# A graph layer over 12,500 nodes: the nodes' layers in groups of 4 tiles with two buffers each and another order, and the second step's matches ahead of the first table

### What is the reference?

```python
def gnn(x, src, edge_attr, u, W1, b1, W2, b2):   # x 12500x64, 212500 edges of 32 features
    seg_sum = segment_sum(edge_attr, src, 12500)
    seg_max = segment_max(edge_attr, src, 12500)
    cnt = segment_sum(ones, src, 12500)
    seg_mean = seg_sum / maximum(cnt, 1.0)
    seg_max = where(cnt > 0, seg_max, 0.0)
    h = concatenate([seg_sum, seg_max, seg_mean, u[0]], axis=1)
    h = relu(h @ W1 + b1)                        # 97 -> 128
    h = h @ W2 + b2                              # 128 -> 64
    y = x + h
    return (y - mean(y)) / sqrt(var(y) + 1e-5)   # over the 64 features
```

### Which lines change?

The last stage works on 25 groups, 24 of 4 tiles and one of 2. The turned features, the hidden layer and the bank of layer 2 have two buffers each. In a pass VectorE takes the means of group q, finishes group q-2 and takes the norms of group q-1. TensorE turns group q, then does layer 2 of group q-1, then layer 1 of group q. The functions `means`, `norms`, `finish` and the stores take the number of tiles and are otherwise as before; x + b2 is still added in chunks of 7 tiles. At the start, the second step's transposes, matches and their copies on ScalarE come ahead of the first step's places; the first step no longer makes them.

```diff
-    G = 7
-    GROUPS = NT // G
-    GP = GROUPS // 2
-    PIECES = ((0, 4), (4, G))
-
-    XB = GROUPS + 1
-    assert XB < CB0
-    assert GROUPS * G == NT and GROUPS % 2 == 0
+
+    G = 4
+    GROUPS = -(-NT // G)
+    GP = (GROUPS - 1) // 2
+    GLAST = NT - (GROUPS - 1) * G
+    assert GROUPS % 2 == 1 and GLAST >= 2
+
+    XG = 7
+    XB = NT // XG + 1
+    assert XB < CB0 and (XB - 1) * XG == NT
...
+        NH, NY, NP = 2 * G * 3 * F, 2 * G * D, 2 * G * P
         h = flat[:, 0:NH].rearrange("p (a g f) -> p a g f", a=2, g=G)
         y = flat[:, NH:NH + NY].rearrange("p (a g f) -> p a g f", a=2, g=G)
-        hT = flat[0:3 * F, NH + NY:NH + NY + NP].rearrange("p (g n) -> p g n", g=G)
-        r1 = flat[:, NH + NY + NP:NH + NY + 2 * NP].rearrange("p (g n) -> p g n", g=G)
+        hT = flat[0:3 * F, NH + NY:NH + NY + NP].rearrange("p (a n) -> p a n", a=2)
+        r1 = flat[:, NH + NY + NP:NH + NY + 2 * NP].rearrange("p (a n) -> p a n", a=2)
         st = sb("st", [P, 2, G, 6], f32)
         mv = sb("mv", [P, 2, G, 2], f32)
...
         s_const = sem("s_const")
...
-                    finish(q - 3, (q - 3) % 2)
+                    means(q, q % 2, tiles_of(q))
                 if q >= 2:
-                    norms(q - 2, q % 2)
-            finish(GROUPS - 1, (GROUPS - 1) % 2)
+                    finish(q - 2, q % 2, tiles_of(q - 2))
+                if 1 <= q <= GROUPS:
+                    norms(q - 1, (q - 1) % 2, tiles_of(q - 1))
...
                     s = J * i + j
-                    more = not (last and j == J - 1)
                     opens = first and j == 0
-                    if opens:
-                        places(s, j, 0, opens)
+                    more = not (last and j == J - 1) and not opens
                     if more:
-                        transposes(s + 1, (j + 1) % J, opens)
-                    if not opens:
-                        places(s, j, 0)
+                        transposes(s + 1, (j + 1) % J, False)
+                    places(s, j, 0, opens)
                     places(s, j, 1, opens)
                     if more:
                         matches(s + 1, (j + 1) % J, False)
...
             transposes(0, 0, True)
             matches(0, 0, True)
+            transposes(1, 1, True)
             seed(0)
             clear(pN)
+            matches(1, 1, False)
 
...
 
-            def turn(q, b, first):
+            def turn(q, b, n, first=False):
 
                 t.wait_ge(s_mean, q + 1)
-                for c, (k0, k1) in enumerate(PIECES):
-                    if not first:
-                        t.wait_ge(s_hTc, 2 * q - 1 + c)
-                    for k in range(k0, k1):
-                        last = nc.tensor.transpose(pF[0:3 * F, c, (k - k0) * P:(k - k0 + 1) * P], h[:, b, k, :], idf[:])
-                    last.then_inc(s_hT, 1)
-
-            def layer1(q, first):
-                for c, (k0, k1) in enumerate(PIECES):
-                    t.wait_ge(s_hTc, 2 * q + c + 1)
-                    if not first:
-                        t.wait_ge(s_r1, 2 * q - 1 + c)
-                    mm(pF[:, 2 + c, 0:(k1 - k0) * P], w1[:], hT[:, k0:k1, :], start=True, stop=True).then_inc(s_l1, 1)
-
-            def layer2(q, first):
                 if not first:
-                    t.wait_ge(s_y, q)
-                for c, (k0, k1) in enumerate(PIECES):
-                    t.wait_ge(s_r1, 2 * q + c + 1)
-                    for k in range(k0, k1):
-                        last = mm(pC[:, k * D:(k + 1) * D], r1[:, k, :], w2[:], start=True, stop=True)
+                    t.wait_ge(s_hTc, q - 1)
+                for k in range(n):
+                    last = nc.tensor.transpose(pF[0:3 * F, b, k * P:(k + 1) * P], h[:, b, k, :], idf[:])
+                last.then_inc(s_hT, 1)
+
+            def layer1(q, b, n, first=False):
+                t.wait_ge(s_hTc, q + 1)
+                if not first:
+                    t.wait_ge(s_r1, q - 1)
+                mm(pF[:, 2 + b, 0:n * P], w1[:], hT[:, b, 0:n * P], start=True, stop=True).then_inc(s_l1, 1)
+
+            def layer2(q, b, n, first=False):
+                t.wait_ge(s_r1, q + 1)
+                if not first:
+                    t.wait_ge(s_y, q - 1)
+                for k in range(n):
+                    last = mm(pY[b][:, k * D:(k + 1) * D], r1[:, b, k * P:(k + 1) * P], w2[:], start=True, stop=True)
                 last.then_inc(s_l2, 1)
 
 
-            turn(0, 0, True)
-            layer1(0, True)
-            turn(1, 1, False)
-            layer2(0, True)
-            with t.Fori(0, GP - 1) as m:
-                layer1(2 * m + 1, False)
-                turn(2 * m + 2, 0, False)
-                layer2(2 * m + 1, False)
-                layer1(2 * m + 2, False)
-                turn(2 * m + 3, 1, False)
-                layer2(2 * m + 2, False)
-            layer1(GROUPS - 1, False)
-            layer2(GROUPS - 1, False)
+            turn(0, 0, G, True)
+            layer1(0, 0, G, True)
+            turn(1, 1, G, True)
+            layer2(0, 0, G, True)
+            layer1(1, 1, G, True)
+            turn(2, 0, G)
+            layer2(1, 1, G, True)
+            layer1(2, 0, G)
+            with t.Fori(1, GP - 1) as m:
+                turn(2 * m + 1, 1, G)
+                layer2(2 * m, 0, G)
+                layer1(2 * m + 1, 1, G)
+                turn(2 * m + 2, 0, G)
+                layer2(2 * m + 1, 1, G)
+                layer1(2 * m + 2, 0, G)
+            turn(GROUPS - 2, 1, G)
+            layer2(GROUPS - 3, 0, G)
+            layer1(GROUPS - 2, 1, G)
+            turn(GROUPS - 1, 0, GLAST)
+            layer2(GROUPS - 2, 1, G)
+            layer1(GROUPS - 1, 0, GLAST)
+            layer2(GROUPS - 1, 0, GLAST)
...
-                    more = not (last and j == J - 1)
+                    more = not (last and j == J - 1) and not (first and j == 0)
                     if more:
                         copy_T(s + 1, (j + 1) % J, 0)
                     copy_table(K * s + 1, 1)
@@ -1100,7 +1109,7 @@
                     if more:
                         relu_matches(s + 1, (j + 1) % J)
                     copy_table(K * s + 3, 3)
-                    if more:
+                    if not (last and j == J - 1):
                         copy_table(K * s + 4, 0, seeded if j == J - 1 else 0)
                     if not (first and j == 0):
...
             relu_matches(0, 0)
+            copy_T(1, 1, 0)
             copy_table(0, 0, 1)
             a.wait_ge(s_node, 1)
             write_nodes(0, 0, 0)
+            copy_T(1, 1, 1)
+            relu_matches(1, 1)
             sort_round(0, first=True)
             with a.Fori(1, PR - 1) as i:
...
+                act(sd[:, b, 0:n], rs[:, b, 0:n], ACT.Sqrt).then_inc(s_sd, 1)
+
+            copy_h(0, 0, G, True)
+            relu(0, 0, G, True)
+            copy_h(1, 1, G, True)
+            relu(1, 1, G, True)
+            root(0, 0, G)
+            with a.Fori(1, GP) as m:
+                copy_h(2 * m, 0, G)
+                relu(2 * m, 0, G)
+                root(2 * m - 1, 1, G)
+                copy_h(2 * m + 1, 1, G)
+                relu(2 * m + 1, 1, G)
+                root(2 * m, 0, G)
+            copy_h(GROUPS - 1, 0, GLAST)
+            relu(GROUPS - 1, 0, GLAST)
+            root(GROUPS - 2, 1, G)
+            root(GROUPS - 1, 0, GLAST)
```

More of the change, by code:

```diff
@@ L184, in gnn_kernel @@
         flat = xs[:].rearrange("p a b c -> p (a b c)")
-        NH, NY, NP = 2 * G * 3 * F, 2 * G * D, G * P
+        NH, NY, NP = 2 * G * 3 * F, 2 * G * D, 2 * G * P
         h = flat[:, 0:NH].rearrange("p (a g f) -> p a g f", a=2, g=G)
         y = flat[:, NH:NH + NY].rearrange("p (a g f) -> p a g f", a=2, g=G)
-        hT = flat[0:3 * F, NH + NY:NH + NY + NP].rearrange("p (g n) -> p g n", g=G)
-        r1 = flat[:, NH + NY + NP:NH + NY + 2 * NP].rearrange("p (g n) -> p g n", g=G)
+        hT = flat[0:3 * F, NH + NY:NH + NY + NP].rearrange("p (a n) -> p a n", a=2)
+        r1 = flat[:, NH + NY + NP:NH + NY + 2 * NP].rearrange("p (a n) -> p a n", a=2)
         st = sb("st", [P, 2, G, 6], f32)
@@ L210, in gnn_kernel @@
         pF = banks[:, 4:8, :]
+        pY = [banks[:, b, 0:G * D] for b in range(2)]
         s_const = sem("s_const")
@@ L399, in store_group @@
                 sp.dma_start(out_t[:, bass.ds(g * G, G), :], y[:, b, :, :]).then_inc(s_out[b], 16)
-            with sp.Fori(0, GP - 1) as m:
+            with sp.Fori(0, GP) as m:
                 store_group(2 * m, 0)
                 store_group(2 * m + 1, 1)
-            store_group(GROUPS - 2, 0)
             sp.wait_ge(s_yn, GROUPS)
[L406 to L409, removed]
+            sp.dma_start(out_t[:, NT - GLAST:NT - 1, :], y[:, 0, 0:GLAST - 1, :]).then_inc(s_out[0], 16)
+            sp.dma_start(out[(NT - 1) * P:N, :], y[0:NLAST, 0, GLAST - 1, :]).then_inc(s_out[0], 16)
+            sp.wait_ge(s_out[0], 16 * (GP + 2))
+            sp.wait_ge(s_out[1], 16 * GP)
         @block.gpsimd
@@ L763, in _ @@
                 sort_round(i)
```

(70 more changed lines are left out.)

### Where does the old version spend its time?

How to read it: one execution, slowest core, us unless ns; L and a number is a source line. 1 busy time by engine, 2 the same in 40 slices (tenths; PEclk the granted TensorE clock), 3 DMA queues, 4 the chain that set the end, 5 groups by cost and what they waited for, 6 DMA issues and landing times.

```text
span 2512.2 us, 51590 instructions
## 1 busy us (share of the span) xinstructions
PE 1795.9 (71%) x12230; PEld 1445.1 (58%) x12438; DVE 1296.2 (52%) x6361; ACT 1190.9 (47%) x3818; POOL 1791.7 (71%) x1881
## 2 busy tenths in 40 slices
PE   7887778878887878777777888667667676620187
PEld 6765556666665766666666666556555555510065
DVE  9943333333344444444444456656565576349556
ACT  9954444444454454544545445445444454410022
POOL 1067777777777777777777777777777777777674
PEclk8777665565567576766676655766675676665555
DMA  2011111111111111111111131432344323336422
GB/s 73 0 23 26 27 26 26 27 26 27 26 26 27 26 27 26 27 26 26 27 26 27 26 99 26 131 103 81 106 131 130 94 64 96 95 125 258 172 45 50
DMA packets 300543, 152.62 MB, mean 61 GB/s; under 512 B 263595, under 2 KB 293478, under 8 KB 297158
## 3 DMA queue, kind: packets, MB, share of 16 engines
q1 hardware_dynamic: 240998, 117.43, 16.4%
q0 software_dynamic: 59488, 34.66, 6.3%
HBM read 65.97 MB, written 85.97 MB: 60 GB/s over the span
## 4 chain that ended last, share of the span: by engine, by line
POOL 46%; issue 26%; DVE 9%; PE 8%; DMA 7%; ACT 2%; POOLq 1%; DVEq 0%; ACTq 0%; SPq 0%
POOL sorted_rows L444 42%; DMA sorted_rows<-feat,pos 6%; DVE sc L673 4%; POOL sc L485 4%; DVE sc L527 2%; PE banks L955 2%; PE banks L948 2%; ACT table L1081 2%; PE banks L937 1%; DMA feat<-in_edge_attr 1%; PE banks L927 1%; PE banks L935 1%; POOLq L442 1%; PE banks L956 0%; DVE picked L628 0%
## 5 line engine op out<-in xcount | busy, mean ns | idle before, releaser
L444 POOL DMA_INDIRECT sorted_rows<-feat,pos x1657 | 1591.7, 961 | 509.6 <-issue 486.6
L955 PE MATMUL banks<-table,loTf 128*128 128x98 f32 x3328 | 987.4, 392 | 0.0
L628 DVE SCALAR_TENSOR_TENSOR picked<-banks,oh_hi 128x98 f32<-128x98 f32 x1660 | 332.4, 256 | 912.5 <-PE banks L956 906.9
L948 PE MATMUL banks<-oh_hi,oh_lo 128*128 128x98 bf16 x1664 | 451.3, 271 | 461.1 <-ACT table L1081 460.9
L955 PEld LDWEIGHTS banks<-table,loTf 128*128 128x128 f32 x3328 | 759.5, 281 | 0.1
L948 PEld LDWEIGHTS banks<-oh_hi,oh_lo 128*128 128x128 bf16 x1664 | 209.3, 126 | 688.3 <-ACT table L1081 684.5
L1081 ACT ACTIVATE table<-banks 128x98 f32<-128x98 f32 x1664 | 422.7, 254 | 155.5 <-PE banks L948 149.4
L956 PE MATMUL banks<-oh_hi,earlier 128*128 128x98 bf16 x1664 | 455.1, 273 | 0.0
L1072 ACT ACTIVATE earlier<-banks 128x512 bf16<-128x512 f32 x416 | 248.6, 598 | 379.8 <-PE banks L937 379.4
L1087 ACT ACTIVATE feat<-node 128x4 f32 (+1 forms) x416 | 86.3, 208 | 439.6 <-DMA sorted_rows<-feat,pos 439.3
L1068 ACT ACTIVATE loT<-banks 128x512 bf16<-128x512 bf16 x416 | 245.7, 591 | 82.8 <-PE banks L927 70.4
(11 more groups left out here) (150 smaller groups left out, 1266.0 us busy)
## 6 DMA issues: line engine op xcount, KB each, us to landing
scanned_rows<-sc SPq DMA_DIRECT2D x12, 4224.0 KB, 13.0
sorted_rows<-feat,pos POOLq DMA_INDIRECT x1661
feat<-in_edge_attr SPq DMA_DIRECT2D x415, 64.0 KB
xs<-sorted_rows SPq DMA_DIRECT2D x12, 2178.0 KB
out<-xs SPq DMA_DIRECT2D x13, 224.0 KB
scanned_rows<-sc SPq DMA_DIRECT2D x2, 1280.0 KB, 5.1
h<-scanned_rows,endi POOLq DMA_INDIRECT x98
sc<-scanned_rows,endi POOLq DMA_INDIRECT x98, 2.4
```

Source lines behind the costliest of these rows:

```text
L444: g.indirect_dma_start(rows_dram[ph], bass.IndirectOffsetOnAxis(pos[0:parts, j, k:k + 1], 0), feat[0:parts, j, k, :], None).then_inc(s_sca ...
L628: nc.vector.scalar_tensor_tensor(out=picked[:, k, :], in0=pG[:, j % 2, k * NT:(k + 1) * NT], scalar=1.0, in1=oh_hi[:, j, :, k], op0=ALU.mu ...
L948: mm(C, oh_lo[:, j, :, k], oh_hi[:, j, :, k], start=False, stop=True, skip_group_check=True).then_inc(s_C, 1)
L955: mm(row, loTf[:, j % 2, k, :], table[:, k % 2, :], start=True, stop=False)
```

### How long did it take before?

| | before |
|---|---|
| time, median of 3 runs | 2511.72 us |
| profiled execution's own time | 2513.89 us |
| its span | 2512.2 us |
| GpSimd busy | 1791.7 us (71%) |
| GpSimd's scatters, L444: 1657, each, and idle ahead of them | 961 ns, 509.6 us in all |
| TensorE / VectorE / ScalarE busy | 71% / 52% / 47% |
| GpSimd's gathers of the second part, L485: first and last of 98 start | 2365.85 and 2489.00 us |
| VectorE starts the last group's means | 2491.65 us |
| granted clock of TensorE from 2366 to 2512 us | 0.50, but for 0.59 from 2440 to 2460 us |

### What was predicted before the run?

GpSimd's back-to-back scatters were to carry the start's gain to the end, and VectorE's loop of 5.35 us to bound the last stage. With 1.6 us from the start, nothing from the stage and 0.4 from the last store: 2509.0 us, range 2501 to 2514.

### Faster or slower?

The kernel needs nearly the same time, 0.16% less.

| | before | after |
|---|---|---|
| time, median of 22 runs each | 2512.18 us (2508.30 to 2514.62) | 2507.09 us (2505.02 to 2511.74) |
| ratio, with 95% interval | | 0.9984 (0.9979 to 0.9990) |
| profiled execution's own time, span | 2513.89, 2512.2 us | 2511.74, 2509.9 us |
| first gather of the second part starts | 2365.85 us | 2365.68 us |
| store of the last group starts | 2509.14 us | 2507.66 us |

The change makes the kernel faster by 0.16% (0.10 to 0.21) by the ratio; between the two medians it is 5.1 us, 0.20%. The traced execution of after is the slowest of its 22: 18 of them took 2505.0 to 2508.6 us and 4 took 2511.0 to 2511.7.

A forecast was written before the change was run, and what follows sets the result against it.

The forecast's parts named there:

- the start: First steps of the sort: transposes and matches made during the start table save 1.2 to 2 us, taken as 1.6.
- the last stage: Final gathers and VectorE passes: the new order gives nothing, as a growing backlog offsets the shorter tail.
- a smaller last store: End of the last stage: the smaller final store saves some 0.4 us.
- the clock for the last stage: Last stage: if TensorE's full clock made the loop as short as the gathers, the end would come near 2501 us.
- a loop of 5.35 us a group: Last stage: means 0.87, turn and layer 2 2.8, norms 1.7 us; longer than 5.08 us of gathers for 4 tiles.
- The tail behind the last means: End of the last stage: the time from last means to last store shrinks from 17.5 to some 8.8 us.
- the backlog: Last stage: VectorE falls behind the gathers, so the last means start near 2500.4 us instead of 2491.65.
- The way to slower: Last stage: waits for output stores or 0.1 us dearer handovers make the loop 5.65 us, time 2516; slower had chance 0.10.

The follow-up runs named there:

- the start alone: The kernel before with only the change's start: second step's transposes and matches moved ahead of the first step's places; 2508.21 us median, ratio 0.9985.
- the last stage alone: The changed kernel with the second step's transposes and matches put back inside the first step, keeping the new last stage; 2510.57 us median, ratio 0.9995.
- the kernel with the gap filled: The kernel before, with TensorE repeating the first step's transposes and matches, unread, around the start table; 2510.05 us median, ratio 0.9992.
- the table ahead of the moved work: The changed kernel with the start table ahead of the second step's transposes and matches on TensorE and their first copy on ScalarE; 2508.37 us, one run.

### Why was the prediction right, and where it was wrong?

The prediction was 2509.0 us, most likely within 0.2% of before; it is 2507.09, less by 0.16% by the ratio and by 0.20% between the medians. The time lies in the range; the gain behind it was under-forecast. I gave 1.6 us to the start, nothing to the last stage and 0.4 to a smaller last store, which is 2.0 us together (and 2509.7 us, not the 2509.0 that I wrote), and 5.1 us were measured. That the total still fell within 0.2% is luck: both terms that gave a gain were too small. With the start alone the kernel took 2508.21 us against 2512.05 (ratio 0.9985, 0.9976 to 0.9994), and with the last stage alone 2510.57 (ratio 0.9995, 0.9986 to 1.0004).

**The main cause of the measured gain is the work moved at the start**, 3.8 us of the medians when made alone. It pays because GpSimd then issues its scatters back to back, one in about 1.27 us, for the next 2,100 us: what is won ahead of them reaches the end. In the trace of that kernel the first gather of the second part starts 2241.35 us after the first step's one-hots (VectorE's first work of the sort), in three traces with the old start after 2244.90 to 2246.41.

**How much it wins hangs on TensorE's clock, and that is the step of the prediction that failed.** I took a fixed 1.2 to 2 us, as if the second step's transposes and matches were free beside the start table, and named the clock for the last stage only. In a trace of the changed kernel at half clock (1.2 GHz, from 122 us on) they were not free: the start table was copied 6.10 us after the one-hots instead of 4.81. The first step shrinks from 4.67 to 3.47 us, but the fifth scatter, the first with rows of the second step, comes after 16.97 us instead of 16.83: nothing gained. Part of that is the clock and not the order, since the kernel before still had full clock from 122 to 124 us; what its order costs at half clock throughout, no trace shows. At full clock (2.4 GHz), in a run of the start alone, the start table was copied after 4.83 us, the fifth scatter came after 13.63 us, and two waits of GpSimd worth 0.98 us were gone: 4.2 us gained. By one trace of each kernel, about 3.0 of these are the clock's and 1.2 the shorter first step's: with the old order, useless work in the gap and full clock, the fifth scatter came after 14.78 us and the waits were gone too (2510.05 us median, ratio 0.9992, 0.9983 to 1.0001). The Trainium skill, page "TensorE: Matmul & The Clock Gate", section "The HAM clock gate", says that one and the same kernel has different numbers of matmuls at the low clock from run to run, and calls this "run-variable". The traces here agree that the clock varies so: two runs of the changed kernel reach the fifth scatter after 16.96 and 16.97 us, and in one the clock is at full by 140 us, in the other at half until 160.

**Whether the change makes the full clock likelier stays open, and with it how most runs of the changed kernel come by their gain.** For it: three traces of the old start all fell to half between 124 and 126 us, the start alone and the kernel with the gap filled stayed at full to 140 us, and 18 of 22 runs of the changed kernel lie 2.4 us and more below the other four. Against it: all four traces of the changed kernel fell to half by 124 us, and so did two more kernels with the same start (the norms one group later, the table ahead of the moved work); in the trace of the start alone the clock had changed level before the first step (0.50 from 116 to 120 us, 1.00 from 122); and with the gap filled it was full already before the filling. In no trace of the changed kernel did the fifth scatter come sooner than 16.49 us. Its fastest traced run, 2508.73 us, had the clock at full by 140 us and a faster stream of scatters behind it (2093.5 us from the fifth to the last, against 2096.2 in the trace of 2511.74 us), of which the two missing waits are 1.0 us; the rest has no cause that the traces name.

**The last stage gave no gain from its order, as forecast.** I said that the means, the turn, layer 2 and the norms form a loop of 5.35 us a group, longer than the 5.08 us in which GpSimd gathers 4 tiles; it is 5.26 in most passes and 5.32 in the mean, and the gathers of that trace came at 5.02 us for 4 tiles. I had the last means at 2500.4 us and the last store at 2509.2; they came at 2499.29 and 2507.66. The tail behind the last means fell from 17.5 to 8.4 us (8.8 forecast), and the backlog ate that: the last group's means began at 2499.29 us, though its last gather had been issued at 2487.41. From the first gather to the last store the old stage took 141.42 to 143.29 us in four runs, the new one 141.34 to 141.98 in six. That is 0.7 us between the means (142.31 and 141.65), no more than the scatter of such traces, beside 0.8 us for the last store (3.06 us from its start to the end before, 2.24 after), which I had put at 0.4. The sum is the 1.5 us measured with the stage alone, whose ratio does not exclude 1.

**That the loop, not TensorE's speed or the small operations, makes the backlog is shown by breaking it.** With the norms and the finishing one group later, and groups, buffers and TensorE's order kept, the means waited for the gathers again (5.01 us a pass in the mean), the last ones began at 2491.48 us, and first gather to last store fell from 141.98 to 137.72 us in the traces. TensorE was at half clock in that stage all the same (0.51). How much of these 4.3 us the kernel keeps is less clear: it took 2506.91 us, ratio 0.9974 (0.9965 to 0.9984) to the kernel before, where the changed kernel took 2507.09 and had 0.9984 (0.9979 to 0.9990).

The way to slower, a loop of 5.65 us through the stores, did not come: VectorE's waits in the pass name layer 2 alone.

### What carries over to other kernels?

Smaller groups shorten the tail of a pipeline only if each pass still fits in the time of its source: add up every engine's work from one input to the next along the waits, since an engine that waits in a pass for what it set off in the same pass (means, turn, layer 2, norms: 5.26 us against gathers at 5.02 to 5.08) falls behind even when no engine is full. Work moved into a gap can delay what stands behind it in that engine's queue (the start table 1.3 us later at half clock, not at all at full), so where a path runs through TensorE in short bursts, price it at both clocks and trace several runs. The clock can decide whether a gain of 4 us is seen in a trace at all, and so a single trace, here of the slowest of 22 runs, can show no gain where the runs have one.

### What did the runs show of the hardware?

- TensorE stayed at half clock while it was busy nearly all the time: in the trace of after 3.84 of the 4 us from 126 to 130, 9.37 of the 10 us from 130 to 140 and 8.75 of the next 10, with a granted clock of 0.50. The Trainium skill, page "TensorE: Matmul & The Clock Gate", section "The HAM clock gate", says that "the default state is throttled, and activity releases the throttle". In this trace the clock was still 0.50 from 150 to 160 us (busy 8.12 of 10) and rose only after 160 us; the measurement decides here.
- The same start had very different clocks from run to run (0.50 or 1.00 from 126 to 130 us), yet two runs of kernels that differ only in the last stage (after and the norms later) had tables copied within 0.01 us of each other up to 148 us, with the same clock (0.50 from 122 to 160 us).
- GpSimd's gathers in the last stage took 123.15 us from first to last in one run of before and 121.69 in another of the same kernel, and its scatters from the fifth to the last 2092.7 to 2098.4 us in eleven traces; one trace is not enough to price 1 us of such a stream.
